# Leaving out warm-up matmuls and splitting the first modulation between ScalarE and VectorE in a transformer block on eight cores

## What was changed

The two matmuls of ones after the first modulation and the one between the transposes are left out. The first modulation's scale goes to bank `o_ps` and its shift to bank `u_ps`; VectorE computes the scale in one instruction (matmul result + bias + 1), and ScalarE computes the shift alone. GpSimd no longer makes `1 + bias` for the first modulation, and makes that of the second one after its two powers. The other modulations compute what they did.

```diff
-WARM = {"inputs": 11, "modulation": 2, "h1": 1, "expert's norm": 2, "expert's row": 2}
+WARM = {"inputs": 11, "expert's norm": 2, "expert's row": 2}
...
-        mod_bank = [o_ps, o_ps, o_ps]
+        mod_bank = [[o_ps, u_ps], [o_ps, o_ps], [o_ps, o_ps]]
...
             pool.wait_ge(x_in[0], 16)
-            for k in range(2):
-                nc.gpsimd.tensor_scalar(plus_one[:, k:k + 1], cols[:, R_NORM + 2 * k:R_NORM + 2 * k + 1], 1.0, None, ALU.add).then_inc(one_added, 1)
             power(0, N_X, 2)
             power(1, N_X + 2, 2)
+            nc.gpsimd.tensor_scalar(plus_one[:, 1:2], cols[:, R_NORM + 2:R_NORM + 3], 1.0, None, ALU.add).then_inc(one_added, 1)
...
+            def shift(k, done):
+                nc.scalar.activation(mod[:, k, 1:2], mod_bank[k][1][:, 2 * k + 1:2 * k + 2], ACT.Identity,
+                                     bias=cols[:, R_NORM + 2 * k + 1:R_NORM + 2 * k + 2]).then_inc(done, 1)
+
             def modulation(k, done):
                 act.wait_ge(mod_ps, k + 1)
-                act.wait_ge(one_added, k + 1)
-                for j, bias in enumerate((plus_one[:, k:k + 1], cols[:, R_NORM + 2 * k + 1:R_NORM + 2 * k + 2])):
-                    nc.scalar.activation(mod[:, k, j:j + 1], mod_bank[k][:, 2 * k + j:2 * k + j + 1], ACT.Identity, bias=bias).then_inc(done, 1)
-
-            modulation(0, mod0_set)
+                act.wait_ge(one_added, 1)
+                nc.scalar.activation(mod[:, k, 0:1], mod_bank[k][0][:, 2 * k:2 * k + 1], ACT.Identity, bias=plus_one[:, k:k + 1]).then_inc(done, 1)
+                shift(k, done)
+
+            act.wait_ge(mod_ps, 1)
+            act.wait_ge(x_in[0], 16)
+            shift(0, mod0_set)
             act.wait_ge(mod0_set, 2)
...
-            def modulation(k):
+            def modulation(k, parts, done):
...
-                for j in range(2):
-                    nc.vector.tensor_scalar(mod[:, k, j:j + 1], mod_bank[k][:, 2 * k + j:2 * k + j + 1],
+                for j in parts:
+                    nc.vector.tensor_scalar(mod[:, k, j:j + 1], mod_bank[k][j][:, 2 * k + j:2 * k + j + 1],
                                             cols[:, R_NORM + 2 * k + j:R_NORM + 2 * k + j + 1], 1.0 - j,
-                                            ALU.add, ALU.add).then_inc(mod2_set, 1)
+                                            ALU.add, ALU.add).then_inc(done, 1)
...
+            dve.wait_ge(mod_ps, 1)
+            modulation(0, (0,), mod0_set)
             dve.wait_ge(own_turned, 1)
             dve.wait_ge(mod0_set, 2)
             modulate(h1T[:, 0:P], own_ps[:, 0:P], 0, h1_done)
...
             modulation(0).then_inc(mod_ps, 1)
-            keep_clock(s_ps[1], WARM["modulation"])
             pe.wait_ge(ident_done, 1)
             turn(n[:, 0, :], own_ps[:, 0:P], 1).then_inc(own_turned, 1)
             turn_rows(0).then_inc(turned, 1)
-            keep_clock(s_ps[1], WARM["h1"])
             turn_rows(1).then_inc(turned, 1)
             do_unit(("Q", 0))
```

More of the change, by code:

```diff
@@ L669, in _ @@
             dve.wait_ge(mod_ps, 3)
-            modulation(2)
+            modulation(2, (0, 1), mod2_set)
             dve.wait_ge(t2_done[1], 1)
@@ L741, in modulation @@
                 for j in range(2):
-                    last = mm(mod_bank[k][:, 2 * k + j:2 * k + j + 1], w[:, j * D:(j + 1) * D], cols[:, R_COND:R_COND + 1],
+                    last = mm(mod_bank[k][j][:, 2 * k + j:2 * k + j + 1], w[:, j * D:(j + 1) * D], cols[:, R_COND:R_COND + 1],
                               start=True, stop=True)
```

## What the kernel has to compute

```python
def adaln(x, t, w, b):
    emb = t @ w + b
    scale, shift = jnp.split(emb, 2, axis=-1)
    return layernorm(x) * (1.0 + scale) + shift
...
h1 = adaln(x, t, norm1_w, norm1_b)
x = mha(h1, h1, attn1_wq, attn1_wk, attn1_wv, attn1_wo, attn1_bo) + x
h2 = adaln(x, t, norm2_w, norm2_b)
x = mha(h2, context, attn2_wq, attn2_wk, attn2_wv, attn2_wo, attn2_bo) + x
h3 = adaln(x, t, norm3_w, norm3_b)
x = glu_ff(h3, ff_w1, ff_b1, ff_w2, ff_b2) + x
```

## The kernel as it stood

| | |
|---|---|
| median of 3 runs | 72.11 us (72.08 to 73.26) |
| span of the profiled execution, slowest core (7) | 71.0 us |
| spans of cores 0 to 7 | 69.9, 70.3, 69.9, 70.5, 70.3, 70.2, 69.7, 71.0 us |
| TensorE busy | 63.7 us (90%) |
| VectorE busy | 45.6 us (64%) |
| ScalarE busy | 43.0 us (60%) |
| GpSimd busy | 16.4 us (23%) |
| mean granted clock, cores 0 to 7 | 0.992 to 1.000 |
| chain that ended last | PE 69%, ACT 9%, DVE 8%, DMA 7%, issue 2% |

### Profiler output for the unedited kernel

How to read it: one execution, slowest core, us unless ns; L and a number is a source line. 1 busy time by engine, 2 the same in 40 slices (tenths; PEclk the granted TensorE clock), 3 DMA queues, 4 the chain that set the end, 5 groups by cost and what they waited for, 6 DMA issues and landing times.

```text
span 71.0 us, 1416 instructions; the slowest of 8 cores (69.7 to 71.0 us)
## 1 busy us (share of the span) xinstructions
PE 63.7 (90%) x494; PEld 48.2 (68%) x494; DVE 45.6 (64%) x120; ACT 43.0 (60%) x96; POOL 16.4 (23%) x35
## 2 busy tenths in 40 slices
PE   5991999999799999999999999999989996899900
PEld 2321768677389876897876799996959495795900
DVE  0095295999947848497399355441868968359770
ACT  5200584639968995959554797910596597595010
POOL 4054049999990002000020002000000300003000
PEclk9999999999999999999999999999999999999996
DMA  0998999999999970000000000000000000000001
GB/s 1 206 75 197 289 364 285 295 319 206 183 276 327 366 306 21 0 0 14 5 0 0 0 0 0 9 0 0 0 0 0 0 9 0 0 0 0 0 0 37
DMA packets 2310, 6.73 MB, mean 95 GB/s; under 512 B 256, under 2 KB 768, under 8 KB 2048
## 3 DMA queue, kind: packets, MB, share of 16 engines
q1 hardware_dynamic: 2304, 6.65, 34.5%
HBM read 6.58 MB, written 0.07 MB: 94 GB/s over the span
## 4 chain that ended last, share of the span: by engine, by line
PE 69%; ACT 9%; DVE 8%; DMA 7%; issue 2%; SPq 1%; DVEq 0%; ACTq 0%
PE t_ps L850 9%; PE t_ps L873 8%; DMA nw<-in_all 7%; PE s_ps L826 6%; ACT prob L392 4%; PE u_ps L766 4%; DVE Klo L544 3%; PE s_ps L884 3%; PE s_ps L873 3%; PE s_ps L737 2%; PE t_ps L766 2%; ACT L454 2%; PE o_ps L742 2%; PE u_ps L773 2%; PE s_ps L981 1%
## 5 line engine op out<-in xcount | busy, mean ns | idle before, releaser
L392 ACT ACTIVATE prob<-s_ps,negmax 128x512 f32<-128x512 f32 x16 | 10.9, 700 | 4.1 <-DVE negmax L564 4.1
L564 DVE TENSOR_REDUCE negmax<-s_ps 128x1 f32<-128x512 f32 x16 | 10.4, 679 | 1.3 <-PE s_ps L826 1.2
L400 ACT COPY PT<-t_ps 128x512 f32<-128x512 f32 x13 | 7.7, 589 | 2.8 <-PE t_ps L850 2.7
L850 PE MATMUL t_ps<-ident,prob 128*128 128x128 f32 x56 | 8.4, 275 | 0.0
L850 PEld LDWEIGHTS t_ps<-ident,prob 128*128 128x128 f32 x56 | 6.6, 140 | 1.9 <-issue 1.1
L737 PE MATMUL s_ps<-const-bfloat16-1.0 128*128 128x512 bf16 x18 | 6.8, 522 | 0.8 <-PEq L1072 0.8
L349 POOL COPY rsum<-inverse 128x256 f32<-128x256 f32 x4 | 1.6, 398 | 21.2 <-DVE inverse L570 21.2
L873 PE MATMUL t_ps<-PT,V 128*64 128x128 f32 x96 | 5.9, 276 | 0.1
L406 ACT ACTIVATE mod<-o_ps,plus_one 128x1 f32<-128x1 f32 x2 | 0.5, 262 | 9.0 <-PE o_ps L742 9.0
L873 PEld LDWEIGHTS t_ps<-PT,V 128*64 128x64 f32 x96 | 5.2, 137 | 0.9 <-issue 0.9
L544 DVE TENSOR_TENSOR Klo<-u_ps,Khi 128x512 fp32r<-128x512 f32 x5 | 3.4, 689 | 2.8 <-ACT Khi L383 2.8
(11 more groups left out here) (225 smaller groups left out, 153.0 us busy)
## 6 DMA issues: line engine op xcount, KB each, us to landing
context<-in_all SPq DMA_DIRECT2D x1, 1040.0 KB, 10.5
outs<-in_all SPq DMA_DIRECT2D x1, 1024.0 KB, 17.4
cross<-in_all SPq DMA_DIRECT2D x1, 768.0 KB, 13.0
ffn<-in_all SPq DMA_DIRECT2D x1, 768.0 KB, 19.8
wq<-in_all SPq DMA_DIRECT2D x2, 256.0 KB, 6.5
wk<-in_all SPq DMA_DIRECT2D x2, 256.0 KB, 6.8
wv<-in_all SPq DMA_DIRECT2D x2, 256.0 KB, 7.1
fw<-in_all SPq DMA_DIRECT2D x1, 512.0 KB, 18.6
```

The source lines that it names most:

```text
L392: nc.scalar.activation(prob[:, head % 8, :], s_ps[bank], ACT.Exp, bias=negmax[:, head:head + 1], accum_out=psumr[:, head:head + 1]).then_i ...
L400: nc.scalar.copy(PT[:, slot, :, :], probs_bank(p, h)[:, :].rearrange("p (c q) -> p c q", c=QT)).then_inc(p_read, 1)
L564: nc.vector.tensor_reduce(negmax[:, head:head + 1], s_ps[2 * (p % 2) + h], AX_X, ALU.max, negate=True).then_inc(maxed, 1)
L850: last = nc.tensor.transpose(bank[:, c * P:(c + 1) * P], prob[:, head % 8, c * P:(c + 1) * P], ident[:, :])
```

## Timing with the edit

Run time went up by 1.2%.

| | before | after |
|---|---|---|
| compared executions | 71.97 to 72.60 us | 72.64 and 73.30 us |
| ratio after / before, 95% interval | | 1.0116 [1.0067, 1.0166] |
| span of the profiled execution, slowest core | 71.0 us (core 7) | 71.5 us (core 4) |
| spans of cores 0 to 7 | 69.9, 70.3, 69.9, 70.5, 70.3, 70.2, 69.7, 71.0 | 69.8, 70.0, 71.2, 69.4, 71.5, 69.5, 69.9, 69.6 |
| mean granted clock, cores 0 to 7 | 0.992 to 1.000 | 0.998, 1.000, **0.976**, 0.999, **0.976**, 1.000, 1.000, 1.000 |

Times the 72.09 us of before (median of six), the ratio gives 72.9 us.

The account below looks back on a forecast made before the run. The slowest core was taken as bound by one chain from nw1 to the keys, then TensorE's order; about 0.25 us from Q plus perhaps 0.1 from wk gave 0.25 to 0.35 us less, so 71.85 us, between 71.4 and 72.6.

Parts of the forecast that it names:

- What bounds the stretch: From nw1's landing to the keys, one chain, then TensorE's own order; a gain here should reach the end whole.
- The clock as the strongest way to the other side: Fewer matmuls between 5.4 and 8.3 us: TensorE rises later or falls to 1.2 GHz, about 73.8 us; over 2% slower: 0.10.
- A gain of 0.25 to 0.35 us from the shorter chain: Slowest core: about 0.25 us left of 0.46 as Q starts at 8.32 instead of 8.57; earlier wk may close 0.1.
- h1T begins 0.93 us after the modulation matmuls start: With scale on VectorE (0.14 us) beside shift on ScalarE (0.26), modulation stands at 7.75, h1T begins at 7.80, not 8.05.
- The slowest core is one whose nw1 came late: The slowest core waits for a late nw1 load, so most of the gain was expected to stay.
- A late load can swallow the gain: A core where Q waits for wq (0.58 us) and ScalarE for wk (0.51), as core 3, gains nothing.

## Afterwards

### Why the prediction was wrong

**The main cause of the slowdown is TensorE's clock.** Without the three matmuls of ones between the first modulation and Q, the clock falls to 1.2 GHz on some cores at 7.5 to 7.9 us, for about 3.4 us, just as Q and the keys are computed. In the changed kernel's profile (73.30 us) two of eight cores fell, and the kernel's time is that of the slowest core. Two cores of that execution, with Q started at 7.86 and 7.87 us, show the price: the one that fell was 1.54 us later after the first key products and 1.6 us later at the end. With the matmuls left out and the modulation as before, a core fell in the same way; with the matmuls put back and the split kept, none of 32 did, and the time was that of before (0.9971 [0.9915, 1.0027]).

Counted over executions of eight cores, cores at the mean clock of one fall or more (0.976, and one at 0.945): 4 of 48 in the changed kernel, 5 of 48 with the matmuls alone left out, none of 112 in the kernel before, none of 32 with two of the three put back. A core that ran at 0.81 later on hides such a fall; an estimate (3.4 us at half clock take 1.7 of some 77 us, 0.022) puts it at about 0.82 in place of 0.84. Such cores, from 0.813 to 0.825, are two more in the changed kernel, three with the matmuls alone left out, one of 112 in the kernel before, and none with the split alone or with two put back. So the kernel before may fall too, but far more seldom.

The falls do not explain all of it. In the other compared execution of the changed kernel (72.64 us) no core fell: the slowest ended at 70.8 us at a mean clock of 1.000, and it was not traced. In the experiments, long cores with a mean clock of 1.000 that were traced had a clock that was late to rise (Q at half speed, 1.91 us, on a core that ended at 71.0 us). Whether that was so in the 72.64 us, and whether the change has a part in it, stays open; such cores occur in the kernel before as well (71.4 to 71.8 us, three of 112).

The forecast was 71.85 us, between 71.4 and 72.6. Point by point:

- *What bounds the stretch (one chain from the landing of `nw1` to the keys, then TensorE's own order), and that a shift goes through to the end*: right. The 1.54 us lost at the keys were 1.6 at the end, and in the kernel before the core that started its keys 1.29 us later than another (9.69 against 8.40) ended 1.3 us later (71.0 against 69.7).
- *The clock as the strongest way to the other side (fewer matmuls, so it rises later or falls back), with a chance of 0.10 for slower by over 2%, and left out of the sum*: the mechanism was named; its weight was the step that failed. I took the case that every clock holds as the likeliest, reasoning for one core. With eight cores of which the slowest counts, a fall on one core in twelve (4 of 48) reached three of the six executions, and set the time of two of them (73.30 and 75.05 us). Its price was put at 73.8 us without a sum, 1.7 us above the 72.11 of before; the fall did cost 1.6 us, but on cores that would otherwise have ended at about 69.9 us, where the slowest of before ended at 71.0. So 73.30 us lies below that price, and 72.64 us, without a fall, already lies beyond a range that ended at 72.6. A fall that comes on some cores, in some executions, widens the range upward even where its full price is not paid.
- *A gain of 0.25 to 0.35 us from the shorter chain*: about right on cores that kept their clock, and lost on the kernel. The median span of cores with a mean clock of 0.985 or more is 69.6 us in the changed kernel (36 cores) and 69.9 in the kernel before (108). With the split alone, and with two or one of the three put back, it is 69.9.
- *h1T begins 0.93 us after the modulation matmuls start* (7.80 against 6.87): too short. That took both halves of the modulation as starting when the matmuls end, and the scale on VectorE at 0.14 us. The scale also waits for VectorE, which has the norms in front of it, and took 0.21 us. At the shortest (core 5 of the changed kernel, modulation at 5.61 us) h1T began 1.01 us after, against 1.18 on the slowest core before; with x1 late (core 4) it began 2.11 us after.
- *The slowest core is one whose nw1 came late*: wrong here. On no core did nw1 come as late as on the slowest of before (the modulation began at 5.20 to 5.64 us, there at 6.87), and the slowest core was one that had lost its clock. Which load comes late is drawn anew in each execution.
- *A late load can swallow the gain*: right; in the changed kernel core 1 waited 0.72 us and core 5 0.39 us for wq, and core 0 0.48 us for wk.

### What to carry to other kernels

A matmul that computes nothing may be what keeps TensorE at 2.4 GHz through a thin stretch: before taking it off the critical path, price what follows at 1.2 GHz, and look at every core and several executions, as the slowest core decides. Two such matmuls, 0.43 us, were worth keeping here (71.86 and 71.99 us with them, 72.64 and 73.30 without). At the start of the thin stretch they did better than at its end: three of them moved to just before Q gave 73.31 us, with two cores whose clock was still low, where they took 1.28 us ahead of Q. And moving a small operation to an idle engine helps only if nothing longer stands before it in that engine's order.

### What the runs showed of the hardware that was not expected

- The clock fell although TensorE was never idle for long. On core 4 of the changed kernel the idle times between the first matmuls of ones and Q were at most 0.41 us (on core 2, which fell as well, 0.71 us); it was thinly used (0.65 and 0.59 us busy in the windows from 6 to 8 us). Core 6, with the same two windows at 0.76 and 0.59, did not fall. The two differ in when their clock rose: core 4 ran its first 11 matmuls of ones in 4.34 us, so that some were at full speed, and core 6 in 4.85 us, all at half speed (11 x 0.43 = 4.7, and the end of the last). The three cores that fell in the profiles were all of the first sort (4.17, 4.34 and 4.28 us) and started Q at 7.47 us or later. That is not enough for a fall: with the three matmuls alone left out, a core that took 3.90 us for the first 11 and started Q at 7.97 us, shown 0.72 and 0.62 us busy in the windows from 6 to 8 us, kept its clock. What decides it beyond that, no run here separates.
- The record of the granted clock says 1.00 from the start of every core, also while matmuls of 512 columns follow each other every 0.43 us. On core 5 of the kernel with the three matmuls moved to just before Q, the windows from 6 to 9 us say 1.00 and so does the mean, and the durations say 1.2 GHz up to Q at least (9.06 us). A late rise is seen only in the durations; a fall in both. The Trainium skill, "TensorE: Matmul & The Clock Gate", section "Seeing it yourself", warns that clock events in traces are not to be trusted one by one; these rows agree.
